# The router's gates of an attention and expert block: weights stationary in four column tiles, four token tiles per visit

## The chip, the cores and the metric

The kernel runs on one core of a Trainium2 chip. The metric is the device time of one execution in microseconds, the median of three runs. Times inside the program come from one profiled execution, whose span runs from its first to its last instruction.

## The reference

There are 2048 tokens of 256 channels. The first half is a cross-attention on 64 context tokens (16 heads of 64) with a gated residual; the second half normalises each token again, sends it through two shared experts and through the two of eight routed experts that its gates choose, and adds that with a second gate. Cut to what matters:

```python
x = x + tanh(g_xattn[0]) * attention(layernorm(x), ctx)     # (2, 1024, 256)
xf = layernorm(x).reshape(-1, 256)                          # 2048 tokens
shared_out = (sum_s gelu(xf @ sw1[s] + sb1[s]) @ sw2[s] + sb2.sum(0)) / 2
gates = xf @ router_w + router_b                            # 256 -> 8
topv, topi = top_k(gates, 2);  probs = softmax(topv)
comb = one_hot(topi) weighted by probs                      # (2048, 8)
y_e = gelu(xf @ w1[e] + b1[e]) @ w2[e] + b2[e]              # e = 0..7
x = x + tanh(g_ffn[0]) * (shared_out + sum_e comb[:, e] * y_e)
```

The change concerns the fourth line, the product of 2048 x 256 with 256 x 8, and how its result reaches the choice of the two largest.

## The kernel before

Tokens are worked on in 16 tiles of 128 (NT = 16). All engines run one software pipeline over them: `attention(eng, step, before)` calls an engine's `step(i, ...)` for tile steps i = -4 to 18, and there is no planner: the order of an engine's instructions is the order in which its step is written, and engines meet by counting semaphores. Steps below 4 and from 12 on are written out one by one, with `fixed` the step's number; steps 4 to 11 are a hardware loop of two rounds of four steps (u = 0 to 3, `fixed` is None, and `turn` marks u = 0). Work on the routing and the shared experts is hooked in between steps (`before`) or inside them by `fixed`.

In tile step i TensorE does, in this order: the transposes of the attention weights of tile i (`Eb`, line 1219, eight of 128x128; the first four wait for `p_ready` 2i + 1, the second four for 2i + 2) into banks 6 and 7; the transposes of tile i + 3's normalised rows (`zbuf`, line 1231) into bank 0; the scores of tile i + 2 (line 1252, twelve products); **the gates of tile i - 2** (line 1284: `yTb`, the tile's transposed normalised rows, stationary, `rw_sb`, the router's 8 columns, moving, one product for each half of the channels, into bank 0); the attention output of tile i (line 1296: VW_hi with pt_hi, VW_lo with pt_hi, then, after the wait for `pt_lo`, VW_hi with pt_lo; the transposes of `ybuf`, the second layer norm of tile i - 1, line 1316, stand ahead of the last eight, and in steps 15 and 16 behind them). From step 14 on, pieces of the first shared experts (`hidden_first`, line 1336, and `project_first`, line 1359) fill the steps, and from step 18 on TensorE works on shared and routed experts to the end.

The other engines follow it. VectorE's step: residual add `xs_all` (line 1763) and its statistics, `zbuf` of a later tile, `pt_lo` (line 1794), the sums and the reciprocal of the softmax (`sm`, `rinv`, lines 1808 and 1810), `ybuf` (line 1748), the maximum of the scores (line 1757), and for the gates the logits `lg` (bank 0 plus the router's bias, line 1823), the eight largest `v8` (line 1826) and, behind the subtraction `Eb` (line 1832), their indices `i8` (line 1838). In steps with `turn`, `ybuf` stands ahead of the sums. ScalarE: exponentials, `pt_hi`, the rows of the scores, the copies `yTb` and `yT` of bank 7 (line 905), and the copies of the two largest values and indices of tile i - 3 into `val` and `idx`. GpSimd: `half_sum` (first half of the softmax's sum, line 645), the scaling of `Eb` by `rinv` (line 662), which releases the transposes of the next step, and in the loop the pieces `sw_lo` of the shared experts' weights (line 688).

The choice is made for eight tiles at a time: `choose(n)` (dif, oh, chosen, lines 1871 to 1875) waits until all values and indices of these tiles are kept (`top_kept`), `count_choices(n, ...)` counts on TensorE (line 1408), and from the counts follow places, names and the gathers of the routed experts' rows. `choose(0)` stands on VectorE at the start of step 12, `choose(1)` behind `columns_rest(1)` (line 1854) after the last step.

```python
                if has(i - 2):
                    pe.wait_ge(yt_ready, i - 1)
...
                    for k in range(KD):
                        last = nc.tensor.matmul(bank[0][:, 0:E], yTb[:, par, k, :], rw_sb[:, k, :],
                                                start=(k == 0), stop=(k == KD - 1))
                    last.then_inc(l_psum, 1)
```

## Time and profile before

| | |
|---|---|
| runs | 381.46, 380.31, 380.45 us |
| median | 380.45 us |
| span of the profiled execution | 378.1 us |
| TensorE busy | 370.8 us, 98% of the span |
| VectorE busy | 282.0 us, 75% |
| ScalarE busy | 241.7 us, 64% |
| GpSimd busy | 221.4 us, 59% |

The runs' median lies 380.45 - 378.1 = 2.35 us above the span; this is the start and the end outside of the first and the last instruction. The busy time of an engine is the time in which at least one of its instructions runs; the granted clock of TensorE is in the highest tenth in all 40 slices of the page. Line numbers of rows are those of the kernel before.

### The profile page before, as it was taken

The page shows a single profiled execution, that of the slowest core. Times are in us where ns is not written, and L with a number is a line of the kernel's source. Part 1 is how long each engine was busy: PE and PEld are TensorE (multiplying, and loading weights), DVE is VectorE, ACT ScalarE, POOL GpSimd, SP SyncE. Part 2 cuts the span into 40 slices and gives each one's busy share as a digit, 9 for nine tenths or more (in the row PEclk, how much of TensorE's full clock was granted, in tenths as well). Part 3 has the DMA queues.
Part 4 walks back from the last instruction along what each step waited for, and adds up shares of the span by engine and source line. Part 5 has one row for each costly group of instructions (what it writes and reads, how often), then busy time and mean ns, then how long its engine had stood idle before and what let it go on. Part 6 is the DMA issues. An engine that isn't in the chain of part 4 may idle for free.

```text
span 378.1 us, 8799 instructions
## 1 busy us (share of the span) xinstructions
PE 370.8 (98%) x2773; PEld 352.3 (93%) x2774; DVE 282.0 (75%) x612; ACT 241.7 (64%) x540; POOL 221.4 (59%) x262
## 2 busy tenths in 40 slices
PE   8999999999999999999999999999999999999996
PEld 7898989999999989999999999999999997999995
DVE  5798799978988988799898897555556555554486
ACT  3666545665665545787878757766666665777850
POOL 8367657688878764377885226546565655653200
PEclk9999999999999999999999999999999999999999
DMA  7990000001000048511940022222223233650397
GB/s 219 313 340 6 2 14 29 16 21 35 14 14 14 29 142 333 222 32 14 300 138 2 14 46 84 80 63 85 83 79 89 85 84 111 210 144 30 110 350 251
DMA packets 33839, 40.15 MB, mean 106 GB/s; under 512 B 9674, under 2 KB 26508, under 8 KB 33676
## 3 DMA queue, kind: packets, MB, share of 16 engines
q1 hardware_dynamic: 28960, 29.40, 25.0%
q0 software_dynamic: 4768, 10.28, 8.9%
q8 instruction: 19, 0.31, 0.4%
q14 instruction: 16, 0.13, 0.2%
q10 hardware_dynamic: 76, 0.02, 0.0%
HBM read 27.88 MB, written 11.68 MB: 105 GB/s over the span
## 4 chain that ended last, share of the span: by engine, by line
PE 91%; DVE 2%; POOL 2%; issue 2%; DMA 1%; ACT 1%; DVEq 0%; POOLq 0%
PE psum L1336 12%; PE psum L1359 12%; PE psum L1296 10%; PE psum L1252 10%; PE psum L1504 8%; PE psum L1598 8%; PE psum L1478 6%; PE psum L1559 6%; PE psum L1219 3%; PE psum L1138 2%; PE psum L1176 2%; PE psum L1200 2%; PE psum L1583 2%; PE psum L1284 1%; PE psum L1491 1%
## 5 line engine op out<-in xcount | busy, mean ns | idle before, releaser
L743 POOL DMA_INDIRECT y_tok<-ysl,table x39 | 38.9, 996 | 41.7 <-ACT ysl L1029 36.5
L736 POOL DMA_INDIRECT xsl<-y_rows,table x39 | 38.7, 991 | 30.0 <-PE psum L1359 9.6
L709 POOL DMA_INDIRECT names<-named,pos x32 | 37.5, 1170 | 12.8 <-issue 7.9
L662 POOL TENSOR_TENSOR Eb<-Eb,rinv 128x512 f32<-128x512 f32 x32 | 33.5, 1065 | 13.1 <-DVE rinv L1810 13.1
L1073 ACT ACTIVATE hr<-psum,b_cur 128x256 f32<-128x256 f32 x48 | 20.1, 470 | 22.1 <-DVE b_cur L2103 12.3
L905 ACT ACTIVATE yTb<-psum 128x256 f32<-128x256 f32 x16 | 6.2, 385 | 42.7 <-PE psum L1316 42.7
L1598 PE MATMUL psum<-xsT_hi,w_cur 128*128 128x256 f32 x192 | 31.0, 284 | 0.0
L645 POOL TENSOR_TENSOR half_sum<-Eb 128x512 f32<-128x512 f32 x16 | 20.6, 1287 | 12.0 <-ACT Eb L860 11.8
L1598 PEld LDWEIGHTS psum<-xsT_hi,w_cur 128*128 128x128 f32 x192 | 26.5, 192 | 0.0
L2152 DVE TENSOR_TENSOR hr_lo<-hr,hr_hi 128x512 fp32r<-128x512 f32 x24 | 16.6, 692 | 13.2 <-ACT hr_hi L1086 13.0
L940 ACT ACTIVATE early_stage<-psum,vec_col 128x256 f32<-128x256 f32 x48 | 20.0, 467 | 8.8 <-PE psum L1336 8.0
L1029 ACT ACTIVATE ysl<-psum,table 128x256 f32<-128x256 f32 x39 | 17.1, 466 | 12.1 <-PE psum L1478 10.4
L1359 PE MATMUL psum<-sw_hi,early_hT_hi 128*128 128x256 f32 x96 | 24.2, 287 | 0.0
L1359 PE MATMUL psum<-sw_lo,early_hT_hi 128*128 128x256 f32 x96 | 23.9, 283 | 0.0
L2118 DVE COPY hs<-psum 128x512 f32<-128x512 f32 x15 | 10.4, 691 | 17.3 <-PE psum L1559 17.3
L870 ACT ACTIVATE pt_hi<-psum 128x512 fp32r<-128x512 f32 x32 | 17.7, 596 | 7.1 <-PE psum L1219 7.1
L2098 DVE TENSOR_TENSOR xsT_lo<-psum,xsT_hi 128x512 fp32r<-128x512 f32 x12 | 8.3, 691 | 17.8 <-ACT xsT_hi L1035 17.8
L1252 PE MATMUL psum<-A_hi,xn_hi 128*128 128x512 f32 (+1 forms) x64 | 21.4, 416 | 0.0
L1794 DVE TENSOR_TENSOR pt_lo<-psum,pt_hi 128x1024 fp32r<-128x1024 f32 x16 | 19.3, 1206 | 2.5 <-ACT pt_hi L870 2.3
L1757 DVE TENSOR_REDUCE mx<-psum 128x16 f32<-128x1024 f32 x16 | 19.4, 1211 | 1.6 <-PE psum L1252 1.6
L1504 PE MATMUL psum<-w_hi,hr_hi 128*128 x96 | 20.3, 293 | 0.0
L1252 PE MATMUL psum<-A_lo,xn_hi 128*128 128x512 f32 (+1 forms) x64 | 20.0, 394 | 0.0
(276 smaller groups left out, 1255.9 us busy)
## 6 DMA issues: line engine op xcount, KB each, us to landing
w_raw<-in_L_ffn_w SPq DMA_DIRECT2D x2, 4096.0 KB, 15.6
y_got<-y_tok SPq DMA_DIRECT2D x8, 512.0 KB, 8.3
xs_all<-in_x SPq DMA_DIRECT2D x4, 512.0 KB, 12.3
sw_raw<-in_L_ffn_sw SPq DMA_DIRECT2D x2, 1024.0 KB, 13.8
y_rows<-ybuf SPq DMA_DIRECT2D x16, 128.0 KB, 1.7
sw_lo_kept<-sw_lo SPq DMA_DIRECT2D x1, 2048.0 KB, 6.6
sw_lo<-sw_lo_kept SPq DMA_DIRECT2D x8, 256.0 KB, 3.1
out<-xs_all SPq DMA_DIRECT2D x3, 512.0 KB, 3.1
```

Source lines behind the costliest of these rows:

```text
L662: nc.gpsimd.tensor_tensor(Eb[q][:, heads, :], Eb[q][:, heads, :], rinv[:, q, heads].unsqueeze(2).broadcast_to([P, H // 2, CTX]), ALU.mult) ...
L709: nc.gpsimd.indirect_dma_start(names, bass.IndirectOffsetOnAxis(ap=pos[:, k, t:t + 1], axis=0), named[:, k, t, :], None).then_inc(scattere ...
L736: nc.gpsimd.indirect_dma_start(into[:, s % 2, :], None, y_rows, bass.IndirectOffsetOnAxis(ap=table[:, s, 0:1].bitcast(I32), axis=0)).then_ ...
L743: nc.gpsimd.indirect_dma_start(y_tok, bass.IndirectOffsetOnAxis(ap=table[:, s, 1:2].bitcast(I32), axis=0), ysl[:, s % 2, :], None).then_in ...
L1252: last = nc.tensor.matmul(bank[2 + 2 * par + g][:, :], x_part[:, par, k, :], a_part[:, at(b), k, g * BANK:(g + 1) * BANK].rearrange("p b n ...
L1296: last = nc.tensor.matmul(bank[1][:, 0:D], p_part[:, c, :], v_part[:, at(b), c, :].rearrange("p b n -> p (b n)"), start=start and n == 0, ...
L1336: last = nc.tensor.matmul(bank[2 + j][:, u * SUB:(u + 1) * SUB], w_part[:, s, k, hc * P:(hc + 1) * P], x_part[:, :, k, :], start=(n == 0), ...
L1359: last = nc.tensor.matmul(bank[acc + t][:, 0:D], h_part[:, m, t * P:(t + 1) * P], w_part[:, m, :], start=start and m == 2 * j and w_part i ...
L1478: last = nc.tensor.matmul(bank[6 + par][:, 0:D], h_part[:, par, m, :], w_part[:, at(e), m, :].rearrange("p e n -> p (e n)"), start=(n == 0 ...
L1504: last = nc.tensor.matmul(bank[6 + t][:, 0:D], h_part[:, m, t * P:(t + 1) * P], w_part[:, at(e), m, :].rearrange("p e n -> p (e n)"), star ...
L1559: last = nc.tensor.matmul(bank[2 + par][:, :], x_part[:, k, :], w_part[:, at(e), k, :].rearrange("p e n -> p (e n)"), start=(n == 0), stop ...
L1598: last = nc.tensor.matmul(bank[2 + 2 * par + half][:, (m % 2) * 2 * P:(m % 2 + 1) * 2 * P], w1_cur[:, par, w_part, k, m * P:(m + 1) * P], ...
```

## The change

The router's weights become the stationary operand. `rw_sb` is widened from 8 to 32 columns (`GAP`), the rest cleared by VectorE, and its load stands behind that. For tile m of a visit they are put into the columns 32m to 32m + 31 of the array (`tile_position=(0, 32 m)`), and the tile's `yTb`, 128 columns, moves. Four tiles of gates so land as 128 rows (32 for each tile, 8 of them used) by 128 tokens in one bank. ScalarE copies them to `gate_cols`, and one transpose on TensorE turns them back to 128 tokens by 4 x 32 columns. VectorE adds the bias for all tiles of the visit at once, and finds maxima and indices of two tiles in each of the two steps after.

Visits stand in steps 5 and 9 of the loop (u = 1, tiles 0 to 3 and 4 to 7), 13 (tiles 8 to 11), 15 (12, 13) and 17 (14, 15). `yTb` has four slots now, in memory of its own. The visit stands between the VW_lo products and the transposes of `ybuf`; its bank is 6, which `pt_lo` is read from, so the wait for `pt_lo` stands ahead of the VW_lo products in these steps. The last visit (bank 0) stands at the end of step 17, and is turned back after two pieces of `project_first`. The copies of values and indices move from ScalarE (each step) to VectorE (once for each visit). ScalarE's pairs 2 and 3 of the first shared experts, in step 17 before, stand in steps 17 and 18. The diff, cut:

```diff
-            ("ybuf", [P, 2, D], F32), ("yTb", [P, 2, KD, P], F32), ("vbd", [P, NPAIR, BATCH, P], F32)])
+        yTb = at_words("yTb", [P, GATED, KD, P], AT_Y + D)
+        gate_cols = at_words("gate_cols", [P, P], AT_Y + D + GATED * KD * P)
-        rw_sb = sb("rw_sb", [P, KD, E])
+        rw_sb = sb("rw_sb", [P, KD, GAP])
+        LATE_GATES = {LOOP1 + 1: (2, LOOP1 - 4, GATED), LOOP1 + 3: (3, LOOP1, 2), LOOP1 + 5: (4, LOOP1 + 2, 2)}
+        def gated(i, fixed, u, j):
+            return (j, i - 5, GATED) if u == 1 else LATE_GATES.get(fixed)
+        def lower(n):
+            return 0 if peeled(n) and n == LAST_GATES else 6
+        def turned_to(n):
+            return (0, P) if peeled(n) and n > 2 else (1, D)
...
-                if has(i - 3):
-                    act.wait_ge(idx_ready, i - 2)
-                    nc.scalar.activation(val[:, at(i - 3), :].rearrange("p a k -> p (a k)"), v8[:, q, 0:TOPK], ACT.Copy
-                                         ).then_inc(top_kept, 1)
-                    nc.scalar.activation(idx[:, at(i - 3), :].rearrange("p a k -> p (a k)"), i8[:, q, 0:TOPK], ACT.Copy
-                                         ).then_inc(top_kept, 1)
+                if due:
+                    act.wait_ge(gates_psum, n + 1)
+                    nc.scalar.activation(gate_cols[0:tiles * GAP, :], bank[lower(n)][0:tiles * GAP, 0:P], ACT.Copy
+                                         ).then_inc(gates_kept, 1)
...
-                if has(i - 2):
-                    pe.wait_ge(yt_ready, i - 1)
-                    for k in range(KD):
-                        last = nc.tensor.matmul(bank[0][:, 0:E], yTb[:, par, k, :], rw_sb[:, k, :],
-                                                start=(k == 0), stop=(k == KD - 1))
-                    last.then_inc(l_psum, 1)
+                def gates_of(n, first, tiles):
+                    for k in range(KD):
+                        for m in range(tiles):
+                            last = nc.tensor.matmul(bank[lower(n)][m * GAP:(m + 1) * GAP, 0:P], rw_sb[:, k, :],
+                                                    yTb[:, first % GATED + m if peeled(first) else m, k, :],
+                                                    start=(k == 0), stop=(k == KD - 1), tile_position=(0, m * GAP))
+                    last.then_inc(gates_psum, 1)
-                    output(((pt_hi, VW[0]), (pt_hi, VW[1])), True, False)
+                    output(((pt_hi, VW[0]),), True, False)
+                    if due:
+                        pe.wait_ge(pt_lo_ready, i + 1)
+                    output(((pt_hi, VW[1]),), False, False)
+                    if due:
+                        gates_of(*due)
+            def gates_back(n, tiles):
+                into, at_col = turned_to(n)
+                pe.wait_ge(gates_kept, n + 1)
+                nc.tensor.transpose(bank[into][:, at_col:at_col + tiles * GAP], gate_cols[0:tiles * GAP, :],
+                                    ident[0:tiles * GAP, 0:tiles * GAP]).then_inc(l_psum, 1)
...
+                if chosen_from is not None:
+                    logits(chosen_from, late[2] if late else GATED)
-                    nc.vector.tensor_tensor(lg[:, par, :], bank[0][:, 0:E], rb_bc[:, :], ALU.add).then_inc(l_ready, 1)
-                    nc.vector.max(v8[:, par, :], lg[:, par, :]).then_inc(val_ready, 1)
-                    nc.vector.max_index(i8[:, par, :], v8[:, par, :], lg[:, par, :]).then_inc(idx_ready, 1)
+            def logits(n, tiles):
+                from_bank, at_col = turned_to(n)
+                dve.wait_ge(l_psum, n + 1)
+                src = bank[from_bank][:, at_col:at_col + tiles * GAP].rearrange("p (m g) -> p m g", g=GAP)[:, :, 0:E]
+                nc.vector.tensor_tensor(lg[:, 0:tiles, :], src, rb_bc[:, :].unsqueeze(1).broadcast_to([P, tiles, E]), ALU.add
+                                        ).then_inc(l_ready, 1)
+            def largest(n, first, m):
...
+                for v in (m, m + 1):
+                    nc.vector.max(v8[:, v, :], lg[:, v, :]).then_inc(val_ready, 1)
+            def where_largest(n, first, m, kept):
...
+                for v in (m, m + 1):
+                    nc.vector.max_index(i8[:, v, :], v8[:, v, :], lg[:, v, :]).then_inc(idx_ready, 1)
+                if kept:
+                    tiles = bass.ds(first - m, m + 2)
+                    dve.wait_ge(idx_ready, first + 2)
+                    nc.vector.tensor_copy(val[:, tiles, :], v8[:, 0:m + 2, 0:TOPK]).then_inc(top_kept, 1)
+                    nc.vector.tensor_copy(idx[:, tiles, :], i8[:, 0:m + 2, 0:TOPK]).then_inc(top_kept, 1)
...
             hidden_rest(0, 3, early)
+            logits(LAST_GATES, 2)
+            largest(LAST_GATES, NT - 2, 0)
+            where_largest(LAST_GATES, NT - 2, 0, True)
             columns_rest(1, early)
             choose(1)
```

How instructions stand is shown at three places. In these rows a name left of the arrow is written and those right of it are read, "psum" is a bank of the matmul results, and a semaphore that an instruction waits for stands in brackets. TensorE first, a step of the loop before: the end of the scores, the gates, and the start of the output.

```order
L1252 MATMUL psum<-A_hi,xn_lo 128x512 x2
L1284 MATMUL psum<-rw_sb,yTb 128x8 [waits xn_raw_ready,yt_ready]
L1284 MATMUL psum<-rw_sb,yTb 128x8
L1296 ISA [waits x1_ready,pt_hi_ready]
L1296 MATMUL psum<-VW_hi,pt_hi 128x256
```

The same engine after the change, step u = 1: the start of the VW_lo products, and from the last of them to the next step's transposes of `Eb`.

```order
L1328 REGISTER_ALU [waits pt_lo_ready]
L1328 MATMUL psum<-VW_lo,pt_hi 128x256
...
L1315 MATMUL psum<-yTb,rw_sb 32x128 x8
L1357 MATMUL psum<-ident,ybuf 128x128 [waits y_ready,pt_lo_ready]
L1357 MATMUL psum<-ident,ybuf 128x128
L1328 MATMUL psum<-VW_hi,pt_lo 128x256 x8
L1375 MATMUL psum<-ident,gate_cols 128x128 [waits gates_kept]
L1249 ISA
L1252 MATMUL psum<-ident,Eb_78 128x128 [waits p_ready]
```

The two products of every step are gone; every fourth step has eight at another place, a wait for `pt_lo` that stood behind VW_lo stands ahead of it, and the turning back waits for ScalarE's copy just ahead of the next step's transposes.

VectorE before, from the maximum in the last step of the loop's body to the first choice (the loop's branch is line 357):

```order
L1757 TENSOR_REDUCE mx<-psum 128x16 [waits s_psum,consts]
L1823 TENSOR_TENSOR lg<-psum,rb_bc 128x8 [waits l_psum,top_kept]
L1826 MAX v_138<-lg 128x8 [waits l_ready,consts]
L1832 TENSOR_TENSOR Eb_77<-psum,mx 128x1024 [waits pt_psum,max_ready]
L1838 MAX_INDEX i_139<-v_138,lg 128x8 [waits val_ready,consts]
L357 COMPARE_AND_BRANCH
L1871 TENSOR_TENSOR dif<-val 128x8 [waits top_kept,tables_ready]
```

The same place after:

```order
L1813 TENSOR_REDUCE mx<-psum 128x16 [waits s_psum,consts]
L1906 MAX v_139<-lg 128x8 [waits l_ready,consts]
L1906 MAX v_139<-lg 128x8
L1888 TENSOR_TENSOR Eb_79<-psum,mx 128x1024 [waits pt_psum,max_ready]
L1913 MAX_INDEX i_140<-v_139,lg 128x8 [waits val_ready,consts]
L1913 MAX_INDEX i_140<-v_139,lg 128x8
L1917 ISA [waits idx_ready]
L1917 COPY val<-v_139 128x8
L1918 COPY idx<-i_140 128x8
L362 COMPARE_AND_BRANCH
L1951 TENSOR_TENSOR dif<-val 128x8 [waits top_kept,tables_ready]
```

The logits have gone one step up, and a second maximum, a second index search and the two copies with a wait ahead of them have come, in front of the next step or, at the loop's end, of the first choice.

VectorE at the end before, behind the positions of the first eight tiles, up to the last choice:

```order
L1862 TENSOR_TENSOR early_hT_lo<-early_stage,early_hT_hi 128x512 [waits sh_hi]
L1823 TENSOR_TENSOR lg<-psum,rb_bc 128x8 [waits l_psum,top_kept]
L1826 MAX v_138<-lg 128x8 [waits l_ready,consts]
L1838 MAX_INDEX i_139<-v_138,lg 128x8 [waits val_ready,consts]
L1862 TENSOR_TENSOR early_hT_lo<-early_stage,early_hT_hi 128x512 [waits sh_hi] x2
L1854 TENSOR_TENSOR early_cols_lo<-yT,early_cols_hi 128x512 [waits cols_hi]
L1871 TENSOR_TENSOR dif<-val 128x8 [waits top_kept]
```

The same place after:

```order
L1942 TENSOR_TENSOR early_hT_lo<-early_stage,early_hT_hi 128x512 [waits sh_hi] x3
L1898 TENSOR_TENSOR lg<-psum,rb_bc 128x16 [waits l_psum]
L1906 MAX v_139<-lg 128x8 [waits l_ready,consts]
L1906 MAX v_139<-lg 128x8
L1913 MAX_INDEX i_140<-v_139,lg 128x8 [waits val_ready,consts]
L1913 MAX_INDEX i_140<-v_139,lg 128x8
L1917 COPY val<-v_139 128x4 [waits idx_ready]
L1918 CAST idx<-i_140 128x4
L1934 TENSOR_TENSOR early_cols_lo<-yT,early_cols_hi 128x512 [waits cols_hi]
L1951 TENSOR_TENSOR dif<-val 128x8 [waits top_kept]
```

The last gates' work, one tile's ahead of two pieces of the shared experts before, is that of two tiles behind them, with the copies, right ahead of the last columns and the choice.

## Rows read from the trace of the kernel before

**Rows 1.** Part 1 of the page: engines, busy us (share of the span), xinstructions.

```profile
PE 370.8 (98%) x2773; PEld 352.3 (93%) x2774; DVE 282.0 (75%) x612; ACT 241.7 (64%) x540; POOL 221.4 (59%) x262
```

**Rows 2.** Waits of TensorE: line <- releaser: us in total, times, longest.

```profile
PE psum L1118 <- POOL before L564: 1.8, 1, 1.8
...
PE psum L1316 <- DVE ybuf L1748: 0.2, 1, 0.2
```

**Rows 3.** Source line 1284, the gates: ns min/median/max, first and last start.

```profile
L1284 PEld LDWEIGHTS psum<-rw_sb,yTb x64: 187/191/193, 53.6 to 157.1; 128*128 128x128 f32 x64
L1284 PE MATMUL psum<-rw_sb,yTb x64: 169/256/277, 53.9 to 157.2; 128*128 128x8 f32 x64
```

**Rows 4.** Timeline of TensorE, tile steps 8, 16: start us, us, operation.

```profile
95.03 1.03 PE L1219 MATMUL psum<-ident,Eb 128*128 128x128 f32 x8
...
98.88 0.51 PE L1284 MATMUL psum<-rw_sb,yTb 128*128 128x8 f32 x4
99.24 1.21 PE L1296 MATMUL psum<-VW_hi,pt_hi 128*128 x8
...
102.41 1.04 PE L1219 MATMUL psum<-ident,Eb 128*128 128x128 f32 x8
...
156.81 0.61 PE L1284 MATMUL psum<-rw_sb,yTb 128*128 128x8 f32 x4
157.28 0.37 PE L1359 MATMUL psum<-sw_hi,early_hT_hi 128*128 128x256 f32 x1
```

**Rows 5.** Chain that ended last, two pieces; then transposes by form.

```profile
6.33 3.60 PE psum L1138 x32
...
102.58 0.87 PE psum L1219 x8
...
L1219 PE MATMUL psum<-ident,Eb 128*128 128x128 f32 x128 | 17.3, 274 | 0.3 <-POOL Eb L662 0.3
```

**Rows 6.** Timeline of TensorE, first products of tile steps 3 and 13.

```profile
57.75 1.26 PE L1219 MATMUL psum<-ident,Eb 128*128 128x128 f32 x8
...
132.00 1.26 PE L1219 MATMUL psum<-ident,Eb 128*128 128x128 f32 x8
```

**Rows 7.** Timelines of VectorE, GpSimd and ScalarE in tile step 8.

```profile
95.78 0.47 DVE L1763 SCALAR_TENSOR_TENSOR xs_all<-psum,tg,xs_all 128x256 f32 x1
...
97.05 0.17 DVE L1786 BATCH_NORM_AGGREGATE mv<-st 128x2 f32<-128x6 f32 x1
...
95.65 1.29 POOL L688 TENSOR_TENSOR sw_lo<-sw_raw,sw_hi  x1
...
98.09 1.29 POOL L645 TENSOR_TENSOR half_sum<-Eb 128x512 f32<-128x512 f32 x1
100.49 2.04 POOL L662 TENSOR_TENSOR Eb<-Eb,rinv 128x512 f32<-128x512 f32 x2 [1.11 <-DVE rinv L1810]
...
101.66 0.39 ACT L905 ACTIVATE yTb<-psum 128x256 f32<-128x256 f32 x1 [2.63 <-PE psum L1316]
```

**Rows 8.** Timelines of VectorE and GpSimd at the start of tile step 12.

```profile
125.30 1.18 DVE L1871 TENSOR_TENSOR dif<-val 128x8 f32<-128x8 f32 x1
...
125.18 1.28 POOL L688 TENSOR_TENSOR sw_lo<-sw_raw,sw_hi  x1
```

**Rows 9.** Timelines of VectorE and TensorE in tile step 15.

```profile
149.46 1.23 DVE L1794 TENSOR_TENSOR pt_lo<-psum,pt_hi 128x1024 fp32r<-128x1024 f32 x1 [0.41 <-ACT pt_hi L870]
...
150.47 1.12 PE L1296 MATMUL psum<-VW_lo,pt_hi 128*128 128x256 f32 x8
```

**Rows 10.** Timelines of VectorE and TensorE around the last choice.

```profile
157.79 0.16 DVE L1823 TENSOR_TENSOR lg<-psum,rb_bc 128x8 f32<-128x8 f32 x1
...
158.49 0.67 DVE L1862 TENSOR_TENSOR early_hT_lo<-early_stage,early_hT_hi 128x512 fp32r<-128x512 f32 x1
...
161.66 0.22 DVE L1875 TENSOR_TENSOR chosen<-oh 128x64 f32<-128x64 f32 x1
...
162.09 0.33 PE L1408 MATMUL psum<-chosen,before 128*128 128x64 f32 x2
```

More of the change, by code:

```diff
@@ L65 @@
 GAP = 32
+GATED = P // GAP
 BLOCKS = P // GAP
@@ L157, in build @@
         assert end <= AT_W + 4 * A_WORDS
-        (Eb0, Eb1, half_sum, zbuf, xn_raw, xn_hi, xn_lo, pt_hi, pt_lo, ybuf, yTb, vbd), scratch = row_of(AT_STEP, [
+        (Eb0, Eb1, half_sum, zbuf, xn_raw, xn_hi, xn_lo, pt_hi, pt_lo, ybuf, vbd), scratch = row_of(AT_STEP, [
             ("Eb0", [P, H, CTX], F32), ("Eb1", [P, H, CTX], F32), ("half_sum", [P, H, CTX // 2], F32),
@@ L363, in attention, with slot, topped @@
                 step(i, i % 2, lambda t: 0 <= t < NT, i)
+        LATE_GATES = {LOOP1 + 1: (2, LOOP1 - 4, GATED), LOOP1 + 3: (3, LOOP1, 2), LOOP1 + 5: (4, LOOP1 + 2, 2)}
+        LAST_GATES = len(LATE_GATES) + 1
+        assert LOOP0 == TOGETHER == GATED and LOOP1 == LOOP0 + 2 * TOGETHER and NT == LOOP1 + 4
+        def gated(i, fixed, u, j):
+            return (j, i - 5, GATED) if u == 1 else LATE_GATES.get(fixed)
+        def slot(t, u):
+            return t % GATED if peeled(t) else (u - 1) % GATED
+        def lower(n):
+            return 0 if peeled(n) and n == LAST_GATES else 6
+        def turned_to(n):
+            return (0, P) if peeled(n) and n > 2 else (1, D)
+        def topped(i, fixed, u, j):
+            if fixed is None:
+                return (j, i - u - LOOP0 + 2 * (u - 2), 2 * (u - 2), u == 3) if u >= 2 else None
+            for step_of, (n, first, tiles) in LATE_GATES.items():
+                if n < LAST_GATES and 1 <= fixed - step_of <= tiles // 2:
+                    m = 2 * (fixed - step_of - 1)
+                    return n, first + m, m, m + 2 == tiles
+            return None
         SW_PIECES = LOOP1 - LOOP0
@@ L623, in _, with step @@
             twice(0)
-            def step(i, par, has, fixed, turn=False):
+            def step(i, par, has, fixed, turn=False, u=None, j=None):
                 q = 1 - par
@@ L851, in gates, with step @@
                 nc.scalar.activation(tg[:, :], gate[:, :], ACT.Tanh).then_inc(tg_ready, 1)
-            def step(i, par, has, fixed, turn=False):
+            def step(i, par, has, fixed, turn=False, u=None, j=None):
                 q = 1 - par
@@ L1204, in values, with step @@
                 pe.wait_ge(ld_b2, (2 + 2 * COPIES) * 16)
-            def step(i, par, has, fixed, turn=False):
+            def step(i, par, has, fixed, turn=False, u=None, j=None):
                 q = 1 - par
@@ L1313, in step @@
                 if has(i - 1):
+                    if not has(i):
+                        pe.wait_ge(yt_ready, i - 1)
                     pe.wait_ge(y_ready, i)
@@ L1733, in alone, with step @@
                 dve.wait_ge(consts, 2)
-            def step(i, par, has, fixed, turn=False):
+            def step(i, par, has, fixed, turn=False, u=None, j=None):
                 q = 1 - par
@@ L1757, in maximum @@
                         nc.vector.tensor_reduce(mx[:, par, :], scores, AX.X, ALU.max).then_inc(max_ready, 1)
+                late = LATE_GATES.get(fixed - 1) if fixed is not None else None
+                chosen_from = j if u == 2 else late[0] if late and late[0] < LAST_GATES else None
                 if has(i - 1):
                     dve.wait_ge(o_psum, i)
+                    if u == 2 or fixed == LOOP1 + 2:
+                        dve.wait_ge(l_psum, chosen_from + 1)
                     row = xs_all[:, at(i - 1), :].rearrange("p a d -> p (a d)")
```

61 lines of the change are left out of this document (35 added, 26 removed).

## The prediction

> **What bounds the kernel now.** The page's first part is read first: TensorE is busy 370.8 us of a span of 378.1 us, VectorE 282.0 [rows 1]. The list of waits of TensorE has six entries, of which the first, at the start of the program, is 1.8 us and the last 0.2 us [rows 2]: nothing else ever holds it for long. So an instruction taken from TensorE shortens the kernel, and one added lengthens it, unless the thing that it waits for next is not earlier too. That second half is the question here, so the timelines of VectorE and GpSimd are read beside TensorE's: how late does each wait end before TensorE asks for it?
>
> **What is removed.** The gates are 32 fp32 products in the code and 64 rows in the trace, two passes each, 128x8 out of a 128x128 weight load [rows 3]. In tile step 8 the four rows start at 98.88 and the next product at 99.24: 0.36 us [rows 4]. Fifteen tiles cost that; the last costs 157.28 - 156.81 = 0.47. Together 15 x 0.36 + 0.47 = 5.87 us of TensorE.
>
> **What a visit costs.** Steps 5, 9 and 13 get a visit of four tiles, steps 15 and 17 one of two. A visit of four issues 8 products, 16 passes, each with 32 columns of weights and 128 fp32 columns moving. No row has such a tile. The nearest rows for a pass are the fp32 products of the start, 32 passes of 128 columns in 3.60 us: 0.112 each [rows 5]. Bound from above: nothing overlaps, 16 x 0.112 = 1.79. From below: the four column tiles run side by side and only the 4 passes of one tile count, 0.45. I take a value between: the passes stand in the order tile 0 twice, tile 1 twice, and so on, so the second pass of one product must wait for its first, while the next tile's first may run beside it; that is 8 + 1 passes in a row, 1.01. The turning back is one transpose, 0.87/8 = 0.11 [rows 5]. The change of the array from whole to tiles and back may empty it: one transpose lasts 274 ns while they come every 109 [rows 5], so an emptying costs up to 0.165; I count one of two per visit. A visit of four is 1.01 + 0.11 + 0.17 = 1.29 (bounds 0.56 and 2.23), one of two tiles 5 x 0.112 + 0.28 = 0.84 (0.56 and 1.34). All: 3 x 1.29 + 2 x 0.84 = 5.55 us, bounds 2.8 and 9.4.
>
> So TensorE's own account is about even. The Trainium skill (TensorEngine Tiling (Array Packing), Tiling Modes, Key Properties) says that tiles execute independently but that changing the tiling mode drains the engine; no row of this trace has a second mode, so the trace neither agrees nor disagrees. By its four-fold speedup with both drains, a visit would be about 0.9 us as an estimate, and the sum below +2.8 instead of +3.9.
>
> **What does not come through.** Each step has a loop of waits: transposes of the weights, copy and exponential on ScalarE, half sums on GpSimd, sums and reciprocal on VectorE, scaling on GpSimd, and then the next step's transposes.
>
> Step 2: the transposes of step 3 last 1.26 us [rows 6] against 0.87 without a wait [rows 5], since the scaling on GpSimd ends late. A gate removed just ahead of them brings nothing: 0.36 lost.
>
> Step 8: the first of each four loop steps asks for the row scale before the half sums. Its statistics end at 97.22, the half sums run 98.09 to 99.38, the scaling 100.49 to 102.53 [rows 7], and the second four transposes, which need it, start at 102.41 + 0.44 = 102.85 [rows 4]. So the loop has 0.3 us of slack here. The change puts a second index search, a wait and the two copies of val and idx on VectorE just ahead of the residual add, which stood at 95.78 [rows 7]. That is about 0.35, half of the 0.70 that one tile's logits, maximum and index take at the end [rows 10]. But GpSimd works on sw_lo from 95.65 to 96.94 [rows 7], and the trace shows what a small VectorE instruction on SBUF does beside it: dif, 128x8, issued at 125.30 while sw_lo ran 125.18 to 126.46, took 1.18 [rows 8]. If the copies are held likewise, the add starts near 97.15, 1.35 late, and everything down to the scaling with it; step 9 would begin 1.1 us later than before instead of 0.36 earlier. If they are not held, about 0.5 of the gain is lost. I take 1.3 lost, nearer to the row of dif. The Trainium skill says the same of the pair (SBUF — State Buffer, Who interferes with whom): a VectorE instruction in a two-port mode and one of GpSimd hold a shared port one at a time; the trace agrees with 1.18 us.
>
> Steps 11 and 12: VectorE does the first choice at the start of step 12 and is then the last to arrive: the transposes of step 13 take 1.26 [rows 6], with the 0.2 wait in it. The copies come ahead of the choice, about 0.3 more; dif's hold is then paid by the copy instead. The two removed gates of these steps (0.72) bring nothing, and 0.3 is added: 1.0 lost.
>
> Step 15: a visit must have pt_lo before the VW_lo products instead of after them, because it writes the bank that pt_lo is read from. Before, these began at 150.47 and pt_lo ended at 149.46 + 1.23 = 150.69 [rows 9], released by ScalarE's pt_hi, whose time the change does not move. With the gate of this step gone TensorE arrives at 150.11 and waits some 0.6: 0.6 lost. What queues behind it is the rest of the step and nothing can pass.
>
> Step 16: the logits of a visit are put between the statistics and what the next row scale waits for: 0.16 [rows 10] and a wait, 0.2 lost on ybuf.
>
> The end: before, the last choice is done at 161.66 + 0.22 = 161.88 and TensorE's count of it starts at 162.09 [rows 10]: no slack worth the name. The change puts the last two tiles' logits, maxima, indices and copies directly ahead of the last columns and that choice. For one tile logits, maximum and index took 157.79 to 158.49, 0.70 [rows 10]; for two, with copies, about 1.2, partly given back as ScalarE no longer copies val and idx. The count is 1.1 later; what TensorE itself is late by the last visit (0.84 - 0.47) hides in that: 0.7 lost.
>
> Lost in all: 0.36 + 1.3 + 1.0 + 0.6 + 0.2 + 0.7 = 4.2 us. At nothing I cost the clearing of rw_sb and the moved load of the router's weights (nothing asks for them before 53.6 [rows 3]), the copy of gate_cols (ScalarE waits 2.63 us for ybuf's transposes there [rows 7], and the last products of the step, about 1 us, cover the copy for TensorE; without that cover some 0.4 a visit), the new wait of the residual add for the turned gates (they are turned ahead of the step's first products at 95.03, the add stood at 95.78 [rows 4, 7]; all of VectorE's step would queue behind it) and the 32 small ScalarE copies taken away, which stood in such waits.
>
> **The sum.** - 5.87 + 5.55 + 4.2 = +3.9 us. The span of 378.1 would be 382.0; the runs' median, 380.45, lies 2.35 above the span, and I keep that: 384.3 us, 1.0% slower. After the attention steps TensorE is the bound to the end, so I see nothing that would give it back.
>
> **The rivals.** (1) The likeliest, as above: 384.3, its own range 382.5 to 386.3. (2) The tiles run side by side without emptying: visits cost 2.8, but the end then hides less (1.0 instead of 0.7): -5.87 + 2.8 + 4.5 = +1.4, 381.9. For it: nothing in the rows forbids it. Against: the two passes of one fp32 product follow each other directly. (3) No overlap: 3 x (1.79 + 0.28) + 2 x (0.90 + 0.28) = 8.6, with 0.3 less at the end +6.6, 387.1. For it: the smallest products there are, the gates, still come 0.36/4 = 0.09 apart [rows 4], so the pace of a pass may be one of issue. (4) Faster: TensorE's account alone decides. Its place is the loop of waits in steps 8 to 16: if that has more room than the timelines show, since every wait follows from TensorE's own earlier start, only step 2 and the end are lost (1.4). With tiles side by side: -5.87 + 2.8 + 1.4 = -1.7, 378.8. It turns faster where visits and lost waits together stay under 5.87. Against it: the 0.2 us waits of steps 3 and 13, which are there already. (5) The tile position changes nothing and the passes cost what they do now, four rows for a tile; then visits cost 4 x 0.36 + 0.11 = 1.55 and 0.83, together 6.3, and the lost waits stay: -5.87 + 6.3 + 4.2 = +4.6, 385.1, counted with (1).
>
> **Chances.** (1) 0.46, (2) 0.22, (3) 0.18, (4) 0.14. Less than 0.3% (1.1 us) is about what a measurement of this kernel can't tell from no change. Faster by more: most of (4), 0.11. Within: the rest of (4) and nearly half of (2), with a little of (1), 0.17. Slower: 0.72. The range leaves out 2 in 10: from 380.2, which cuts most of (4), to 387.0, which cuts half of (3).
>
> **What would show it.** In the profile after: the gate products' 64 rows stand in five groups, and the start of ybuf's transposes after a visit of four lies about 1.2 us behind the end of the VW_lo products; near 0.5 shows (2), near 1.9 shows (3). The loop steps without a visit fall from 7.38 to about 7.03, step 8 grows past 8; VectorE's copy of val at its start takes over 1 us. TensorE's waits list a pt_lo of about 0.6, an Eb from GpSimd of over 1 in the loop, and about 1 for the chosen of the last count. I am wrong if the visits cost under 0.6 each, or if TensorE's total of waits grows by less than 1 us.

## The result

The changed kernel takes 385.44 us (median of 4 runs, 384.24 to 386.32) where the kernel before takes 380.58 beside it: a ratio of 1.0118, interval 1.0097 to 1.0139. The forecast was 384.3, range 380.2 to 387.0. A second set of runs gave 385.12 and 1.0110 (1.0081 to 1.0138).

First part 1 of the page after: TensorE is busy 1.7 us longer, in a span 6.5 us longer [rows 1], so most of the loss is waits.

```profile
PE 372.5 (97%) x2778; PEld 347.9 (90%) x2779; DVE 284.2 (74%) x612; ACT 240.2 (62%) x513; POOL 219.2 (57%) x262
```

TensorE's waits after, in the manner of [rows 2]: line, releaser, total, times, longest.

```profile
PE psum L1357 <- DVE ybuf L1804: 1.6, 2, 1.0
PE psum L1252 <- POOL Eb L697: 1.2, 3, 0.6
...
PE psum L1328 <- DVE xs_all L1823: 0.7, 1, 0.7
...
PE psum L1462 <- DVE chosen L1955: 0.4, 1, 0.4
...
PE psum L1328 <- ACT pt_hi L905: 0.2, 1, 0.2
```

Next the gates' line (compare [rows 3]) and TensorE's timeline around the first visit, in step 5, and the one of two tiles in step 15.

```profile
L1315 PE MATMUL psum<-yTb,rw_sb x64: 272/273/297, 79.3 to 161.3; 128*32 128x128 f32 x64
```

```profile
78.23 1.12 PE L1328 MATMUL psum<-VW_lo,pt_hi 128*128 x8
79.28 0.65 PE L1315 MATMUL psum<-yTb,rw_sb 128*32 128x128 f32 x16
79.85 0.44 PE L1357 MATMUL psum<-ident,ybuf 128*128 128x128 f32 x2
80.04 1.19 PE L1328 MATMUL psum<-VW_hi,pt_lo 128*128 x8
81.08 0.27 PE L1375 MATMUL psum<-ident,gate_cols 128*128 128x128 f32 x1
81.18 1.03 PE L1252 MATMUL psum<-ident,Eb 128*128 128x128 f32 x8
...
86.00 1.12 PE L1328 MATMUL psum<-VW_lo,pt_hi 128*128 x8
86.96 0.38 PE L1357 MATMUL psum<-ident,ybuf 128*128 128x128 f32 x2
87.10 1.20 PE L1328 MATMUL psum<-VW_hi,pt_lo 128*128 x8
...
152.45 1.22 PE L1328 MATMUL psum<-VW_hi,pt_hi 128*128 128x256 f32 x8 [0.22 <-ACT pt_hi L905]
153.78 1.22 PE L1328 MATMUL psum<-VW_lo,pt_hi 128*128 128x256 f32 x8
154.92 0.63 PE L1315 MATMUL psum<-yTb,rw_sb 128*32 128x128 f32 x8
155.48 1.22 PE L1328 MATMUL psum<-VW_hi,pt_lo 128*128 128x256 f32 x8
156.53 0.39 PE L1357 MATMUL psum<-ident,ybuf 128*128 128x128 f32 x2
156.84 0.28 PE L1375 MATMUL psum<-ident,gate_cols 64*128 64x64 f32 x1
157.05 0.50 PE L1390 MATMUL psum<-early_cols_hi,sw_hi 128*128 128x256 f32 x2
```

From the start of the VW_lo products to ybuf's transposes it is 79.85 - 78.23 = 1.62 with a visit and 86.96 - 86.00 = 0.96 without: 0.66. Then come 0.05 more to the pt_lo products, and 0.10 to turn back: a visit of four costs 0.81. Its 16 rows (the passes) start four at a time, 7 ns after one another, and the fours come 0.11 apart (0.13 between the first two). The visit of two has the same four starts: it is 155.48 - 153.78 = 1.70 from the VW_lo to the pt_lo products, 0.74 more than the 0.96 of before, and its turning, a product of 64 rows, takes 157.05 - 156.53 = 0.52 where 0.13 was usual, so 0.39. At 1.13 it is dearer than a visit of four.

The two long losses come from the starts of steps 8 and 12 (compare [rows 7, 8]). VectorE is first, with a copy of the same form at 154.97 for comparison, then GpSimd, then the waits of TensorE that follow: for the scaled Eb of step 9, and for the residual add and ybuf of step 12.

```profile
96.42 1.05 DVE L1917 COPY val<-v 128x8 f32 x1
...
97.46 0.47 DVE L1823 SCALAR_TENSOR_TENSOR xs_all<-psum,tg,xs_all 128x256 f32 x1
...
127.06 1.05 DVE L1917 COPY val<-v 128x8 f32 x1
...
128.89 1.20 DVE L1955 TENSOR_TENSOR chosen<-oh 128x64 f32<-128x64 f32 x1
130.01 0.47 DVE L1823 SCALAR_TENSOR_TENSOR xs_all<-psum,tg,xs_all 128x256 f32<-128x256 f32 x1
...
154.97 0.17 DVE L1917 COPY val<-v 128x8 f32<-128x8 f32 x1
```

```profile
96.16 1.28 POOL L723 TENSOR_TENSOR sw_lo<-sw_raw,sw_hi  x1
...
126.79 1.29 POOL L723 TENSOR_TENSOR sw_lo<-sw_raw,sw_hi  x1
128.64 1.36 POOL L680 TENSOR_TENSOR half_sum<-Eb 128x512 f32<-128x512 f32 x1 [0.55 <-ACT Eb L895]
```

```profile
103.25 0.66 PE L1252 MATMUL psum<-ident,Eb 128*128 128x128 f32 x4 [0.55 <-POOL Eb L697]
104.26 0.66 PE L1252 MATMUL psum<-ident,Eb 128*128 128x128 f32 x4 [0.34 <-POOL Eb L697]
...
130.62 1.19 PE L1328 MATMUL psum<-VW_hi,pt_hi 128*128 128x256 f32 x8 [0.70 <-DVE xs_all L1823]
...
133.74 0.41 PE L1357 MATMUL psum<-ident,ybuf 128*128 128x128 f32 x2 [0.97 <-DVE ybuf L1804]
```

Both copies are held, that is, they end with the piece of GpSimd that runs beside them (97.47 and 97.44; 128.11 and 128.08); where GpSimd does nothing, the copy takes 0.17. In step 12 the late chosen then meets half_sum and is held once more, to 130.09.

The table gives the stretches, in us, between the starts of tile steps (the first product of each on TensorE), up to the last count, which is TensorE's first product of the count for the second eight tiles:

| | before | after | after, second profile |
|---|---|---|---|
| steps 0 to 2 | 22.28 | 22.27 | 22.27 |
| steps 3 to 7 | 37.28 | 36.28 | 36.30 |
| step 8 | 7.38 | 8.08 | 8.11 |
| step 9 | 7.37 | 8.59 | 8.58 |
| steps 10, 11 | 14.78 | 13.99 | 14.00 |
| step 12 | 7.44 | 9.11 | 9.10 |
| step 13 | 7.70 | 8.10 | 8.06 |
| step 14 | 7.73 | 7.29 | 7.29 |
| step 15 to the last count | 14.66 | 16.78 | 16.79 |
| sum | 126.62 | 130.49 | 130.50 |

So the change costs 3.87 us between step 0 and the last count, and 3.88 in the second profile.

### The profile page after: what moved, and what is told of

Its sections match the earlier page's. It is cut to its first block, busy times and chain, and to the rows that moved or that the text cites. A ratio compares the mean times of both kernels' runs of the same rounds, so it can differ in the third digit from the quotient of the medians.

```text
span 384.6 us, 8707 instructions
## 1 busy us (share of the span) xinstructions
PE 372.5 (97%) x2778; PEld 347.9 (90%) x2779; DVE 284.2 (74%) x612; ACT 240.2 (62%) x513; POOL 219.2 (57%) x262
## 4 chain that ended last, share of the span: by engine, by line
PE 75%; DVE 6%; issue 5%; DMA 5%; ACT 4%; POOL 3%; SPq 1%; DVEq 0%; ACTq 0%; POOLq 0%
PE psum L1390 11%; PE psum L1413 11%; PE psum L1328 8%; PE psum L1283 8%; PE psum L1653 7%; PE psum L1559 6%; PE psum L1533 5%; PE psum L1614 4%; PE psum L1252 3%; DMA xs_all<-in_x 3%; DMA xsl<-y_rows,table 2%; PE psum L1233 2%; PE psum L1638 1%; PE psum L1546 1%; PE psum L1357 1%
## 5 line engine op out<-in xcount | busy, mean ns | idle before, releaser
L744 POOL DMA_INDIRECT names<-named,pos x32 | 34.7, 1083 | 14.4 <-issue 7.9
## 6 DMA issues: line engine op xcount, KB each, us to landing
xs_all<-in_x SPq DMA_DIRECT2D x4, 512.0 KB, 13.9
```

The costliest lines, as they stand in the source:

```text
L744: nc.gpsimd.indirect_dma_start(names, bass.IndirectOffsetOnAxis(ap=pos[:, k, t:t + 1], axis=0), named[:, k, t, :], None).then_inc(scattere ...
```

## The experiments

Each was timed beside the kernel before; "to the count" is the sum row of the table.

**The hold, taken away by other copies.** All four maxima and indices in u = 2; ScalarE copies.

```diff
-                return (j, i - u - LOOP0 + 2 * (u - 2), 2 * (u - 2), u == 3) if u >= 2 else None
+                return (j, i - u - LOOP0, 0, False) if u == 2 else None
...
+                if u == 3:
+                    tiles = bass.ds(i - u - LOOP0, GATED)
+                    act.wait_ge(idx_ready, i - u - LOOP0 + GATED)
+                    nc.scalar.activation(val[:, tiles, :], v8[:, 0:GATED, 0:TOPK], ACT.Copy).then_inc(top_kept, 1)
+                    nc.scalar.activation(idx[:, tiles, :], i8[:, 0:GATED, 0:TOPK], ACT.Copy).then_inc(top_kept, 1)
```

> The changed kernel, with the maxima and indices of all four tiles of a loop visit in the step u = 2, and the copies of val and idx for them back on ScalarE in the step u = 3 (the later visits are left as they are). Theory (the copy on VectorE is held by GpSimd's sw_lo, 1.05 us at the start of steps 8 and 12, and what follows it in step 12 slides into half_sum, where chosen takes 1.20): step 8 and step 12 shrink by 1.2 to 1.6 each, dif is held by sw_lo again as it was before the change, and the time is about 382.6. Rival (VectorE simply has more work there, held or not): the copies are worth the 0.35 that they would take unheld, twice, so 384.7.

381.36, ratio 1.0013 (0.9998 to 1.0028), better than the 382.6 of the theory; to the count 127.52. Step 8 fell to 7.26, and step 12 to 7.50, although the choice is held there (the two oh take 1.45). That is 2.97 of the 3.87 us, where the rival had 0.7. But this run takes away more than the hold: the copies' wait ahead of the loop's branch, and the second maxima and indices in the loop's last step, are gone too. The next run keeps these.

**The hold, taken away by moving GpSimd's piece.**

```diff
+        SW_THIRDS = (684, 684, 680)
...
+            return bass.ds((i - u - LOOP0) * SW_PIECE + sum(SW_THIRDS[0:u]), SW_THIRDS[u])
...
-                if fixed is None:
+                if fixed is None and u < 3:
...
-                    piece = bass.ds((i - LOOP0) * SW_PIECE, SW_PIECE)
+                    piece = sw_piece(i, u)
```

> The changed kernel with the copies of val and idx where they are, but the eight pieces of sw_hi and sw_lo cut so that they are done in the steps u = 0, 1, 2 of the loop (684, 684, 680 columns in place of four times 512) and none in u = 3, so GpSimd has no piece beside the copies. Theory (hold): the two copies of val take 0.2 in place of 1.05, steps 8 and 12 give back 0.9 each or a little more (chosen no longer slides into half_sum), less up to 0.5 for the longer pieces: about 383.7. Rival (the copy is slow for another reason, or the steps are bound by something else): the copy stays at 1.05 and the time at 385.4 or more.

382.80, ratio 1.0064 (1.0043 to 1.0085); to the count 128.29, so 2.20 of the 3.87 us came back. The row of the copy (ns: least, median, most) shows no long one:

```profile
L1923 DVE COPY val<-v x5: 170/174/370, 95.6 to 162.5; 128x8 f32 x2, 128x4 f32<-128x4 f32 x2, 128x8 f32<-128x8 f32 x1
```

The copies stay, at the same place, and are short once nothing of GpSimd stands beside them: that shows the hold, apart from the work. What it cost is not the same in both places. Step 12 fell from 9.11 to 7.32. Step 8 fell only from 8.08 to 7.84, step 9 stayed at 8.58, and TensorE still waits 1.1 for the scaled Eb (VectorE's start of step 8 first, then the entry of TensorE's waits):

```profile
95.61 0.17 DVE L1923 COPY val<-v 128x8 f32 x1
...
96.40 0.48 DVE L1829 SCALAR_TENSOR_TENSOR xs_all<-psum,tg,xs_all 128x256 f32 x1 [0.51 <-issue]
```

```profile
PE psum L1258 <- POOL Eb L703: 1.1, 3, 0.4
```

The residual add starts 96.40 - 94.38 = 2.02 behind the start of step 8. With the copies held it was 97.46 - 95.17 = 2.29, and before the change 95.78 - 95.03 = 0.75. So of the 1.54 by which the changed kernel is late there, the hold makes 0.27; 1.27 remain without it. They are the second maximum and index, the copies and their wait, and 0.51 in which VectorE stands idle and the profile names nothing that it waits for. In this gap the loop goes round: its branch starts at 95.81, behind the copies' wait for idx_ready, where before the change it ran beside the subtraction Eb. That the branch makes the gap is likely from its place; no run takes it apart from the wait.

**One column tile.**

```diff
-                    for k in range(KD):
-                        for m in range(tiles):
-                            last = nc.tensor.matmul(bank[lower(n)][m * GAP:(m + 1) * GAP, 0:P], rw_sb[:, k, :],
+                    for m in range(tiles):
+                        for k in range(KD):
+                            last = nc.tensor.matmul(bank[lower(n)][0:GAP, m * P:(m + 1) * P], rw_sb[:, k, :],
...
-                                                    start=(k == 0), stop=(k == KD - 1), tile_position=(0, m * GAP))
+                                                    start=(k == 0), stop=(k == KD - 1), tile_position=(0, 0))
```

> The changed kernel with every gate product of a visit in the first column tile (tile position 0, 0), tile after tile, into 32 rows and four times 128 columns of the bank; what is copied and turned back is then not the gates of tiles 1 to 3 of a visit, so the choices differ. Theory (the visit is cheap, 0.57 for 16 passes, because column tiles run side by side): the passes come one after the other, 16 x 0.112 = 1.8 for a visit of four and 0.9 for one of two, so the visits cost 3 x 1.2 + 2 x 0.35 = 4.3 more, and the time is about 389, less what hides at the end. Rival (the passes are cheap because 32 columns of weights load quickly, not because they stand side by side): 0.57 again, 385.4.

388.39, ratio 1.0198 (1.0181 to 1.0215); to the count 134.86, 4.37 above the changed kernel, where the theory had 4.3. TensorE's timeline in step 5:

```profile
77.09 1.12 PE L1328 MATMUL psum<-VW_lo,pt_hi 128*128 x8
78.14 1.94 PE L1315 MATMUL psum<-yTb,rw_sb 128*32 128x128 f32 x16
80.00 0.44 PE L1357 MATMUL psum<-ident,ybuf 128*128 128x128 f32 x2
```

It is 1.86 for the 16 passes in place of 0.57: by the trace they start 0.109 apart. Four tiles side by side are what makes the visit cheap.

**Another order of the products.**

```diff
-                    for k in range(KD):
-                        for m in range(tiles):
+                    for m in range(tiles):
+                        for k in range(KD):
```

> The changed kernel with the products of a visit in another order: both products of tile 0, then both of tile 1, and so on, each still in its own column tile. In the changed kernel's trace the passes start four at a time, 7 ns apart, and the groups of four 109 ns apart. Theory (tiles overlap where neighbouring instructions are of different tiles, and a tile's own passes follow each other 109 ns apart): four passes of one tile in a row, the next tile's first beside the last of it, so 12 to 13 passes in a row, 1.4 for a visit of four in place of 0.57, and about 0.7 for one of two: 3 x 0.85 + 2 x 0.2 = 3.0 above the changed kernel, 388.2. Rival (the order does not matter, the tiles run apart from each other): 0.57 and 385.2.

384.58, ratio 1.0093 (1.0062 to 1.0123), and the visit lasts as long as before:

```profile
78.02 0.66 PE L1315 MATMUL psum<-yTb,rw_sb 128*32 128x128 f32 x16
78.61 0.44 PE L1357 MATMUL psum<-ident,ybuf 128*128 128x128 f32 x2
```

My theory of the order fell: by the trace the passes start in fours, 13 ns after one another, and the fours 0.11 apart (0.13 between the first two), although the code now has a tile's two products one behind the other. The rows do not name the tile; but passes in one tile came 0.109 apart in the run before, so the four that start together are of four tiles, and the tiles run apart from each other.

**No gates at all**, from the kernel before, twice. First with logits from SBUF:

```diff
-                    for k in range(KD):
-                        last = nc.tensor.matmul(bank[0][:, 0:E], yTb[:, par, k, :], rw_sb[:, k, :],
-                                                start=(k == 0), stop=(k == KD - 1))
-                    last.then_inc(l_psum, 1)
...
-                    nc.vector.tensor_tensor(lg[:, par, :], bank[0][:, 0:E], rb_bc[:, :], ALU.add).then_inc(l_ready, 1)
+                    nc.vector.tensor_tensor(lg[:, par, :], xs_all[:, at(i - 2), 0:E].rearrange("p a d -> p (a d)"), rb_bc[:, :],
+                                            ALU.add).then_inc(l_ready, 1)
```

> The kernel before, with the gates' products left out on TensorE; the logits are the first eight channels of the residual row plus the bias, so that the choices are others but everything after them is still done. Theory (a gate is worth its 0.36 except where the loop of waits takes it: step 2, step 15, and perhaps half of those of steps 8, 11 and 12): -5.87 + 2 x 0.36 + 0.5 = -4.6, so 375.9. Rival (the loop of waits is close behind TensorE in every step, so that little comes through whatever the gates cost): -2 or less, 378.6 and above.

382.56, ratio 1.0047 (1.0030 to 1.0064), slower than before; both theories missed it. The stand-in brought its own fault: with both inputs in SBUF the 128x8 logits met GpSimd too, which the row shows (least, median, most: a median of 874 ns, where logits from PSUM took 0.16 us [rows 10]).

```profile
L1812 DVE TENSOR_TENSOR lg<-xs_all,rb_bc x16: 103/874/880, 58.0 to 159.6; 128x8 f32<-128x8 f32 x16
```

Then with logits from PSUM:

```diff
+                    any_eight = (psum[:, (2 + 2 * par) * BANK:(2 + 2 * par) * BANK + E] if has(i + 2) else
+                                 xs_all[:, at(i - 2), 0:E].rearrange("p a d -> p (a d)"))
+                    nc.vector.tensor_tensor(lg[:, par, :], any_eight, rb_bc[:, :], ALU.add).then_inc(l_ready, 1)
```

> As the run before it without the gates' products of the kernel before, but the stand-in for the logits is read from the scores in PSUM (up to step 13, from the residual row in SBUF after that), as the logits were, so that GpSimd can't hold it: there it took 0.88 in every other step, and that cost what the gates gave. Theory (gates are worth their 0.36 but for steps 2 and 15): the loop steps last 7.03 in place of 7.38, and the time is -5.87 + 0.72 = -5.1 against before, 375.6. Rival (the loop of waits is close behind TensorE): the loop steps stay above 7.2 and the time at 378.6 or more.

380.89, ratio 0.9995 (0.9978 to 1.0013); the choices are others, and what comes behind the last count was longer (214.4 us, 212.4 before), so the stretch to the count is compared: 125.20, 1.42 less than before, where the gates cost 5.87. I expected 5.1; the rival's number came. Thirteen gates up to step 14 gave 2.76 of 13 x 0.36 = 4.7, and from step 15 on 1.3 of that was lost again, though three more gates (1.19) were gone. The two longest waits of TensorE there are for ybuf in steps 12 and 16; below them stands VectorE's ybuf of step 15:

```profile
129.26 0.41 PE L1306 MATMUL psum<-ident,ybuf 128*128 128x128 f32 x2 [0.61 <-DVE ybuf L1738]
...
154.41 0.44 PE L1306 MATMUL psum<-ident,ybuf 128*128 128x128 f32 x2 [0.76 <-DVE ybuf L1738]
```

```profile
150.11 0.41 DVE L1738 TENSOR_SCALAR ybuf<-xs_all,mv,r 128x256 f32<-128x256 f32 x1 [1.56 <-DMA y_rows<-ybuf]
```

So the loss at the end is for the most part not the loop of waits. VectorE stands 1.56 until a store of an earlier ybuf has landed: it was issued at 136.06 and landed at 149.98, just behind a load of 4 MB (w_raw, issued at 134.83, landed at 149.61). Before the change the same store landed at 150.51 and ybuf started at 150.64, with 0.13 to spare. In steps 15 and 16 TensorE then waits 0.21 and 0.76 for ybuf. No run moves that load, so it stays open what the gates would give without it.

**The second profile** of the changed kernel.

> The changed kernel once more, unchanged, for its time beside the others and a second profile. If the 1.15 by which its first profile was late before tile step 0, and the 1.5 lost behind the last count, are chance of one execution, this profile reaches step 0 near 35.5 to 36 and lasts some 212.3 from the last count to the end, as that of before; if the change makes them, they come again.

Step 0 starts at 35.55, as before (35.47), so the first profile's 36.62 was chance. From the last count to the end of TensorE's last product it took 212.91 (first profile 213.88, before 212.37), so 1.0 of the 1.5 there did not come again.

**The end put right.** Visit of step 15 behind the pt_lo products and turned in step 16; last logits one instruction earlier.

```diff
+                    if fixed == LOOP1 + 3:
+                        gates_of(*due)
...
                 if fixed == NT:
+                    gates_back(3, 2)
...
             hidden_rest(0, 2, early)
+            logits(LAST_GATES, 2)
...
             hidden_rest(0, 3, early)
```

> The run with the copies on ScalarE, with all five visits, but at the end: the visit of step 15 stands behind the pt_lo products and is turned back in step 16, behind the next piece of the shared experts; and the last visit's logits, maxima, indices and copies stand one instruction earlier, ahead of the last early_hT_lo. Theory: no wait for pt_lo (0.3) and no wait of the last count for chosen (0.4 to 0.6), so 0.8 below the run with the copies alone: 380.6. Rival (both only move the wait: the logits hold early_hT_lo, which TensorE asks for next): 381.4.

381.66, ratio 1.0010 (0.9992 to 1.0027), no gain; to the count 127.20, 0.32 less than in the run with the copies alone. The rival's time came, by another wait than it named: both waits are gone, but in step 16 VectorE now waits for the turned gates ahead of the statistics' aggregate, and ybuf comes late (VectorE, then TensorE):

```profile
154.40 0.17 DVE L1906 TENSOR_TENSOR lg<-psum,rb_bc 128x16 f32<-128x16 f32 x1 [1.34 <-PE psum L1383]
```

```profile
156.16 0.41 PE L1365 MATMUL psum<-ident,ybuf 128*128 128x128 f32 x2 [0.40 <-DVE ybuf L1812]
```

**Visits for tiles 0 to 11 only**, with ScalarE's copies; the last four tiles as before the change.

```diff
-        LATE_GATES = {LOOP1 + 1: (2, LOOP1 - 4, GATED), LOOP1 + 3: (3, LOOP1, 2), LOOP1 + 5: (4, LOOP1 + 2, 2)}
+        LATE_GATES = {LOOP1 + 1: (2, LOOP1 - 4, GATED)}
...
+                if fixed is not None and NT > i - 2 >= LOOP1:
...
+                        last = nc.tensor.matmul(bank[0][:, 0:E], yTb[:, (i - 2) % GATED, k, :], rw_sb[:, k, 0:E],
```

> The run with the copies on ScalarE (maxima of a loop visit all in u = 2), and visits for tiles 0 to 11 only: the last four tiles get their gates one by one in steps 14 to 17 as in the kernel before, with its copies on ScalarE and its order of the last shared pairs. Theory (a visit of two tiles costs as much as one of four, 0.57 and the turning, and with the wait for pt_lo and the late last choice the three late places lose what the loop gains): from step 14 on it runs as the kernel before, whose last count it reaches 0.6 ahead of, where the run with the copies alone reached it 0.9 behind: about 380.1, 1.3 below that run. Rival (the end is bound by other things): no better than 381.4.

380.95, ratio 0.9987 (0.9967 to 1.0007); to the count 126.17, of it 14.79 behind the start of step 15 (16.64 with all visits). The forecast of 0.6 ahead of before was 0.45 (126.62 - 126.17), too little for the time to tell.

**And the first choice later.**

```diff
-                                  LOOP0 - 2: small_things, LOOP1: lambda: choose(0),
+                                  LOOP0 - 2: small_things, NT - 2: lambda: choose(0),
...
-                    first_counts()
                     hidden_first(0)
+                    first_counts()
```

> The run with visits for tiles 0 to 11 alone, and the first choice moved from the start of step 12 on VectorE to the start of step 14, where GpSimd is idle; its exponent on ScalarE goes to step 15 and its count on TensorE behind the first shared product of step 14. Theory (in step 12 the choice, held by sw_lo, costs 0.4 to 0.5, and in step 14 the work of TensorE covers it): 0.4 below that run, 380.5 where before has 381.1. Rival (steps 14 and 15 have no more room than step 12): no better than that run, 380.9 or more.

379.45, ratio 0.9958 (0.9938 to 0.9978): 0.4% below the kernel before, the only form here whose interval lies below it; to the count 125.64, 0.53 less than the run without this move, where the theory had 0.4. Step 12 fell from 7.53 to 7.01. No run moves the first choice in the kernel before, so it is open how much of the gain belongs to the visits. In step 14 nothing of the choice is held (VectorE):

```profile
138.34 0.16 DVE L1975 TENSOR_TENSOR dif<-val 128x8 f32<-128x8 f32 x1
138.42 0.48 DVE L1977 TENSOR_TENSOR oh<-iota_e,idx 128x64 f32<-128x64 f32 x2
138.93 0.23 DVE L1979 TENSOR_TENSOR chosen<-oh 128x64 f32<-128x64 f32 x1
```

## Why the prediction was right, and where two of its terms were not

The sum was +3.9 and the stretch shows +3.87. What was right is the shape of the account: TensorE's own work changes little, and the waits make the loss. But two terms were off by about 1.1 each, in opposite ways. That they cancel is luck, and in step 8 the size came for a reason that holds only in part.

- Removed, 5.87: the rows say so, and the steps without a visit in which nothing waits (6, 7, 10, 11 and 14) fall by 0.35 to 0.44.
- Visits, 5.55 predicted: measured are 3 x 0.81, then 0.74 + 0.39 for that of step 15, and for the last 161.48 - 160.48 = 1.00 in place of 0.91 with a gate of 0.47, so 0.56, and 0.29 for its turning. Together this is 4.4, within the bounds, 1.1 too high; the estimate of 0.9 a visit that the prediction set beside its own was nearer. The step that failed is "the second pass of one product must wait for its first, while the next tile's first may run beside it", nine passes in a row: there are four, whatever the order. The emptying, priced once at 0.17, is there twice, about 0.09 each, so its sum was right for four tiles (the first pass starts 0.21 behind the last VW_lo, and ybuf 0.20 behind the last pass, where such products start 0.12 and 0.11 apart); for two tiles the turning of 64 rows costs 0.39 and 0.29 where that of 128 rows costs 0.10. The Trainium skill (TensorEngine Tiling (Array Packing), Key Properties) says that tiles run independently and that a change of mode drains the engine; these rows and the kernel in another order agree with both.
- Step 2: 0.36 lost, as predicted.
- Step 8, 1.3 predicted: from its start to the second four transposes of step 9 it took 104.26 - 95.17 = 9.09 in place of 102.85 - 95.03 = 7.82 [rows 4], 1.27 more where 0.36 less was to be had, so 1.63 lost. The copy was held like dif [rows 8], by the row that I took. The step that failed is "If they are not held, about 0.5 of the gain is lost": in the run without the hold the residual add still came 1.27 late, of 1.54, and steps 8 and 9 fell by 0.25. I had put the new work there, with its wait, at about 0.35. So the size is roughly right, and the hold is the smaller part of its cause.
- Steps 11 and 12, 1.0 predicted: step 11 lost nothing, step 12 lost 9.11 - 7.44 + 0.36 = 2.03. The step that failed is "dif's hold is then paid by the copy instead": the copy's hold moved what follows it into half_sum, and chosen was held too. Without the hold step 12 gave 1.79 back, and 1.61 with the copies on ScalarE and the choice still held, so here it is the cause. The Trainium skill (SBUF — State Buffer, Who interferes with whom) says that a VectorE instruction with both inputs in SBUF contends with GpSimd's reads; chosen at 1.20, and the logits at 874 ns from SBUF where PSUM gave 0.16, agree. The dif at 1.18 has both inputs in SBUF too, so it belongs here, and not to the two-port mode that the prediction set beside it.
- Step 15, 0.6 predicted: 0.39 lost at pt_hi and 0.32 at the VW_lo products (153.78 - 152.45 = 1.33, before 150.47 - 149.46 = 1.01), together 0.71. TensorE's list names no pt_lo, but the VW_lo products start 0.06 behind its end (152.50 + 1.22 = 153.72), so that the 0.32 is the wait that I meant. The step 16 term of 0.2 did not show.
- The end, 0.7 predicted: from the product behind the last gates to the count it took 167.11 - 161.48 = 5.63, before 162.09 - 157.28 = 4.81 [rows 4, 10]; less the turning, 0.53 was lost.

The two rows for step 15 are TensorE's before the change and VectorE's after it:

```profile
149.46 1.17 PE L1296 MATMUL psum<-VW_hi,pt_hi 128*128 128x256 f32 x8
```

```profile
152.50 1.22 DVE L1856 TENSOR_TENSOR pt_lo<-psum,pt_hi 128x1024 fp32r<-128x1024 f32 x1
```

Lost in all: 0.36 + 1.63 + 2.03 + 0.71 + 0.53 = 5.3 where 4.2 was said; -5.87 + 4.4 + 5.3 = +3.8.

Of the rivals, (2) was right that the tiles run side by side, and wrong that nothing empties and on the time; by the sign that I named, ybuf 0.50 behind the end of VW_lo (79.85 - 79.35), the visit is nearer to its account than to mine. (3) and (5) fell with the rows of the visit. (4) fell with the waits: those in TensorE's list grew from 3.6 to 8.1 us, with 1.2 for Eb, as named, but 0.4 for the chosen where I named about 1.

From span to time 1.72 us were added in the profiled run (386.32 and 384.6), not 2.35. It is the same in the kernel before: one of its later runs took 379.71 with a span of 378.0. So the execution profiled there took about 379.8, less than any of the three runs of its median, and I had put that difference into what lies outside the span. The medians are 4.86 apart and the stretches 3.87. The second set has 385.12 - 381.08 = 4.04, and the first interval reaches from 3.7 to 5.3 us, so this difference is within the scatter of the runs; the stretch behind the count alone varies from 212.4 to 213.9 over the profiles with unchanged choices.

## What to carry to other kernels

Price a small VectorE instruction by what GpSimd does at that moment, and its followers too: one that is held pushes the next into the next piece of GpSimd (step 12). Price a wait for the engine's own result at the end of a loop's body as well: in step 8 the new work and its wait made the residual add 1.27 late with no hold at all. And where TensorE is busy 98% of the span, other engines and loads can still be so close behind it that little of what is taken from it comes through (1.42 of 5.87 here, with about 1.0 lost to the wait for a store behind a load), so test the ceiling by leaving the work out before building a cheaper form of it.

## What the runs showed of the hardware that was not expected

The passes of different column tiles start 7 ns after one another, or 13 ns with the products tile by tile, and two tiles take as many starts as four (four, 0.11 to 0.13 apart). One column tile alone is no faster a pass than the whole array: 0.109 apart, as the transposes. A store issued 1.2 us behind a 4 MB load landed 13.9 us later, 0.37 behind the load, where the median of such stores is 2.8.
